# The order of token chunks in the projections of a head pair, and the place of one weight load

**Profiler page.** How to read it: one execution, slowest core, us unless ns; L and a number is a source line. 1 busy time by engine, 2 the same in 40 slices (tenths; PEclk the granted TensorE clock), 3 DMA queues, 4 the chain that set the end, 5 groups by cost and what they waited for, 6 DMA issues and landing times.

```text
span 3271.1 us, 83338 instructions; the slowest of 8 cores (3240.0 to 3271.1 us)
## 1 busy us (share of the span) xinstructions
PE 3018.0 (92%) x34274; PEld 1845.9 (56%) x34274; DVE 636.8 (19%) x1105; ACT 2204.1 (67%) x2481; POOL 546.7 (17%) x581
## 2 busy tenths in 40 slices
PE   5689945999999999999999998888999999989998
PEld 3445522555555555555555554444777777766776
DVE  6721100111111111111111110445111111111111
ACT  6789945999999999999999999885111111111111
POOL 1000332000000000000000001112333333333332
PEclk9789977999999999999999999999999999999999
DMA  9856543667666656666665633113763664788210
GB/s 280 291 179 209 177 109 65 141 151 155 145 156 154 140 149 151 149 162 142 151 151 139 149 98 136 53 66 94 232 193 61 169 141 94 182 173 179 41 21 1
DMA packets 154410, 460.45 MB, mean 141 GB/s; under 512 B 85696, under 2 KB 85904, under 8 KB 112832
## 3 DMA queue, kind: packets, MB, share of 16 engines
q0 software_dynamic: 76256, 266.88, 35.5%
q1 hardware_dynamic: 77792, 188.24, 20.0%
HBM read 673.10 MB, written 174.67 MB: 259 GB/s over the span
## 4 chain that ended last, share of the span: by engine, by line
PE 80%; ACT 6%; DMA 5%; issue 4%; DVE 3%; POOL 1%; SPq 0%; DVEq 0%; POOLq 0%; ACTq 0%
PE psA L813 20%; PE psB L689 19%; PE psA L671 17%; PE psK L593 6%; PE psV L601 5%; ACT pt L892 5%; PE psB L834 5%; PE psV L834 2%; PE psK L834 2%; DMA xown<-xno 2%; DMA xst<-x 2%; PE psK L597 1%; POOL slot L474 1%; PE psK L746 1%; PE psV L746 1%
## 5 line engine op out<-in xcount | busy, mean ns | idle before, releaser
L892 ACT ACTIVATE pt<-psA 128x1024 bf16<-128x1024 f32 x2048 | 1908.3, 1053 | 139.6 <-PE psA L671 133.4
L689 PEld LDWEIGHTS psB<-vx,pt 128*128 128x128 bf16 x16384 | 613.7, 98 | 491.7 <-issue 491.6
L689 PE MATMUL psB<-vx,pt 128*128 128x65 bf16 x16384 | 861.2, 195 | 24.0 <-DVE cx L1193 18.7
L671 PE MATMUL psA<-qt,kt 64*128 64x512 bf16 x4096 | 802.9, 387 | 20.7 <-ACT pt L892 19.2
L813 PE MATMUL psA<-xtb,ring 128*128 128x256 bf16 x5888 | 653.3, 274 | 17.1 <-issue 14.6
L813 PEld LDWEIGHTS psA<-xtb,ring 128*128 128x128 bf16 x5888 | 578.8, 98 | 92.7 <-issue 18.3
L929 ACT ACTIVATE silb<-psA 128x512 f32<-128x512 f32 x184 | 109.9, 598 | 533.8 <-PE psA L813 533.8
L593 PE MATMUL psK<-xnTs,wqkv 128*128 128x512 bf16 x1024 | 371.3, 396 | 100.6 <-DMA bvr<-bv_r 82.8
L671 PEld LDWEIGHTS psA<-qt,kt 64*128 64x128 bf16 x4096 | 202.6, 92 | 416.7 <-issue 328.4
L520 POOL DMA_INDIRECT ring<-wsc,widx x276 | 275.7, 999 | 590.4 <-PE psA L813 341.5
L601 PE MATMUL psV<-wqkv,xnTs 128*128 128x128 bf16 x4096 | 368.2, 220 | 2.9 <-issue 2.9
(11 more groups left out here) (178 smaller groups left out, 1184.3 us busy)
## 6 DMA issues: line engine op xcount, KB each, us to landing
xnTs<-xnT SPq DMA_DIRECT2D x112, 1024.0 KB, 7.0
wsc<-gate_up POOLq DMA_DIRECT2D x64, 1024.0 KB, 9.2
xst<-x SPq DMA_DIRECT2D x64, 512.0 KB, 14.2
wsc<-down POOLq DMA_DIRECT2D x32, 1024.0 KB, 8.8
xnT<-xnTs SPq DMA_DIRECT2D x16, 1024.0 KB, 10.3
xs<-zero POOLq DMA_DIRECT2D x1, 11776.0 KB, 51.3
xre<-x SPq DMA_DIRECT2D x16, 512.0 KB, 3.6
out<-outst POOLq DMA_DIRECT2D x16, 512.0 KB, 3.4
```

Of the source, the lines that this page charges most:

```text
L671: mm = E.matmul(psA[:, o:o + 512], kt[p % 2][hh * 64:hh * 64 + 64, kc * 128:(kc + 1) * 128], qt_[p % 2][hh * 64:hh * 64 + 64, qb * 512:(qb ...
L689: mm = E.matmul(psB[:, hh * 512 + j * 65:hh * 512 + j * 65 + 65], pt[:, po:po + 128], vx[p % 2][:, vo:vo + 65], start=(kc == 0 and j == 0) ...
L892: E.activation(pt[:, (g % 4) * 1024:(g % 4 + 1) * 1024], psA[:, (g % 2) * 1024:(g % 2 + 1) * 1024], AF.Exp, bias=EXP_BIAS, scale=0.125).th ...
```

**Timings so far.**

| What | Value |
|---|---|
| Time, median of 3 runs | 3321.32 us (3263.89 to 3417.2) |
| Profiled execution | 3272.65 us |
| Its span, slowest core (core 7) | 3271.1 us |
| Spans of the 8 cores | 3240.0 to 3271.1 us |
| TensorE matmuls busy | 3018.0 us, 92% |
| ScalarE busy | 2204.1 us, 67% |
| Mean granted TensorE clock, core 7 | 0.972 |
| Core 7, 440 to 540 us: TensorE / ScalarE busy | 17.04 / 15.29 us of 100 |
| Core 7, 1000 to 1400 us: TensorE / ScalarE busy | 393.81 / 394.76 us of 400 |
| Core 0, 460 to 480 us: DMA | 1 GB/s |

**Computes.**

```
xn = layernorm(x)                                  # x: 2 x 8192 x 1024
q, k, v = xn @ Wq + bq, xn @ Wk + bk, xn @ Wv + bv # 16 heads of 64
ctx = softmax(q k^T / 8) v                         # over all 8192 tokens of the sequence
attn = layernorm(xn + ctx @ Wo + bo) * gamma + beta
ffn = sum over the top 2 of 8 experts:  prob * (silu(xn @ gate) * (xn @ up)) @ down
out = x + attn + ffn
```

**Change tried.** Each pair's preparation takes the chunks in an order of its own (ORDER): first the three that the preparation before it used last and that still lie in the three buffers, then the others. Only the 13 others are loaded (91 loads in place of 112); the counts of buffers and of semaphores follow from that. Queries are projected where a chunk below 4 comes up in that order. The third pair's weights (p = 0 in next_weights) are issued by POOL after the store of xno, in the first steps of attention, ahead of the zero fill and the scatters; the later pairs' weights stay where they were.

```diff
--- before.py
+++ after.py
@@ -72,7 +72,20 @@
     return out
 
 
-def side_work():
+def chunk_order():
+
+
+    out = [list(range(NCH))]
+    for _ in range(1, NP):
+        left = out[-1][-3:]
+        out.append(left + [c for c in range(NCH) if c not in left])
+    return out
+
+
+ORDER = chunk_order()
+
+
+def side_work(order):
 
 
 
@@ -80,7 +93,7 @@
     for c in range(NCH):
         v = [("v", c, (j, h)) for j in range(4) for h in range(2)]
         units += [("k", c, i) for i in range(DC)]
-        if c < OCH:
+        if order[c] < OCH:
             units += v[:4] + [("q", c, i) for i in range(DC)] + v[4:]
         else:
             units += v
@@ -92,7 +105,7 @@
     return at
 
 
-SIDE = side_work()
+SIDE = [side_work(order) for order in ORDER]
 
 
 TE = TQ - 4
@@ -118,19 +131,40 @@
 ACT_TAIL = tail_events([(("rstd", 0), 19)])
 
 
+def bank_use():
+
+    out = {}
+    for m in range(NP * NCH):
+        out[m, 0] = len(out)
+        if m >= NCH and ORDER[m // NCH][m % NCH] < OCH:
+            out[m, 1] = len(out)
+    return out
+
+
+GEN = bank_use()
+
+
 def gen_a(m, q):
 
 
-    p, c = m // NCH, m % NCH
-    if p == 0:
-        return c
-    return NCH + (NCH + OCH) * (p - 1) + (2 * c + q if c < OCH else OCH + c)
-
-
-def chunk_loads(m):
-
-    first = NCH + (m - NCH) % 3
-    return (m - first) // 3 + 1
+    return GEN[m, q]
+
+
+def load_of(m):
+
+
+    return (NCH - 3) * (m // NCH) + m % NCH
+
+
+def last_use(n):
+
+    return NCH * (n // (NCH - 3)) + n % (NCH - 3)
+
+
+def chunk_loads(n):
+
+    first = NCH + (n - NCH) % 3
+    return (n - first) // 3 + 1
 
 
 def build_program():
@@ -347,7 +381,8 @@
             return ctxb[:, n * D:(n + 1) * D] if n < TQ else xnb[:, (n % 3) * D:(n % 3 + 1) * D]
 
         def chunk(m):
-            return xnT[:, (m % 3) * DC * 512:(m % 3 + 1) * DC * 512]
+            sl = load_of(m) % 3
+            return xnT[:, sl * DC * 512:(sl + 1) * DC * 512]
 
         def chunk3(m):
             return chunk(m).rearrange("p (c n) -> p c n", c=DC)
@@ -382,17 +417,19 @@
                 for n in range(16 + 4 * c, min(20 + 4 * c, NT)):
                     load_tile(n)
 
-            for m in range(NCH, NP * NCH):
-                c = m % NCH
-                if m < 2 * NCH:
-                    E.wait_ge(d_st[c % 3], 16 * (c // 3 + 1))
-                if m - 3 < NCH:
-                    E.wait_ge(d_st[m % 3], 16 * ((m - 3) // 3 + 1))
-                    if m - 3 < OCH:
-                        E.wait_ge(t_q, m - 2)
-                E.wait_ge(t_k, gen_a(m - 3, 1 if (m - 3) % NCH < OCH and m - 3 >= NCH else 0) + 1)
-                E.wait_ge(t_v, m - 2)
-                E.dma_start(out=chunk(m), in_=d_xnT[c]).then_inc(d_xt[m % 3], 16)
+            for p in range(1, NP):
+                for k in range(3, NCH):
+                    m = NCH * p + k
+                    n, c = load_of(m), ORDER[p][k]
+                    if p < 3:
+                        E.wait_ge(d_st[c % 3], 16 * (c // 3 + 1))
+                    if n - 3 < NCH:
+                        E.wait_ge(d_st[n % 3], 16 * ((n - 3) // 3 + 1))
+
+                    used = last_use(n - 3)
+                    E.wait_ge(t_k, gen_a(used, 1 if (used, 1) in GEN else 0) + 1)
+                    E.wait_ge(t_v, used + 1)
+                    E.dma_start(out=chunk(m), in_=d_xnT[c]).then_inc(d_xt[n % 3], 16)
 
 
             E.wait_ge(t_pv, (NP - 1) * STEPS)
@@ -441,10 +478,20 @@
             E.dma_start(out=rcon[:], in_=d_rc).then_inc(d_pre, 16)
             load_weights(1)
 
+            def next_weights(p):
+
+                E.wait_ge(t_k, gen_a(NCH * p + NCH - 1, 0) + 1)
+                E.wait_ge(t_v, NCH * (p + 1))
+                E.wait_ge(v_v, NCH * (p + 1))
+                if p == 0:
+                    E.wait_ge(t_q, OCH)
+                load_weights(p + 2)
+
             E.wait_ge(a_nm, TQ)
             E.wait_ge(t_s, 1)
             E.dma_start(out=d_xno.rearrange("(t p) d -> p t d", p=128),
                         in_=ctxb[:].rearrange("p (t d) -> p t d", t=TQ)).then_inc(d_xn, 16)
+            next_weights(0)
             E.wait_ge(v_cst, 2)
             E.wait_ge(t_s, KC)
             E.dma_start(out=d_xs.rearrange("(p n) d -> p n d", p=128),
@@ -480,13 +527,8 @@
 
             k = 0
             for p in range(NP - 1):
-                if p + 2 < NP:
-                    E.wait_ge(t_k, gen_a(NCH * p + NCH - 1, 0) + 1)
-                    E.wait_ge(t_v, NCH * (p + 1))
-                    E.wait_ge(v_v, NCH * (p + 1))
-                    if p == 0:
-                        E.wait_ge(t_q, OCH)
-                    load_weights(p + 2)
+                if p and p + 2 < NP:
+                    next_weights(p)
                 while k < NPC and CAST_AT + CAST_EVERY * k < STEPS * (p + 1):
                     E.wait_ge(t_s, CAST_AT + CAST_EVERY * k + 1)
                     e, sub = k // NPIECE, k % NPIECE
@@ -695,11 +737,12 @@
                 p = g // STEPS + 1
                 if g % STEPS == 0:
                     E.wait_ge(d_w0[p % 2], 64 * (p // 2 + 1))
-                for kind, c, i in SIDE[g % STEPS]:
-                    m = NCH * p + c
+                for kind, k, i in SIDE[p][g % STEPS]:
+                    m = NCH * p + k
                     if kind == "k":
                         if i == 0:
-                            E.wait_ge(d_xt[m % 3], 16 * chunk_loads(m))
+                            if k >= 3:
+                                E.wait_ge(d_xt[load_of(m) % 3], 16 * chunk_loads(load_of(m)))
                             E.wait_ge(v_k, gen_a(m, 0))
                         mm = k_part(p, m, i)
                         if i == DC - 1:
@@ -950,13 +993,13 @@
                 E.bn_aggr(mv[:, 2 * n:2 * n + 2], stats[:, so:so + 12]).then_inc(v_ag, 1)
 
             def evacuate_k(m):
-                p, c = m // NCH, m % NCH
+                p, c = m // NCH, ORDER[m // NCH][m % NCH]
                 E.wait_ge(t_k, gen_a(m, 0) + 1)
                 E.tensor_scalar(out=kt[p % 2][:, c * 512:(c + 1) * 512], in0=psK[:], scalar1=bkr[:, p:p + 1],
                                 scalar2=None, op0=ALU.add).then_inc(v_k, 1)
 
             def evacuate_q(m):
-                p, c = m // NCH, m % NCH
+                p, c = m // NCH, ORDER[m // NCH][m % NCH]
                 E.wait_ge(t_k, gen_a(m, 1) + 1)
                 E.tensor_scalar(out=qt_[p % 2][:, c * 512:(c + 1) * 512], in0=psK[:], scalar1=bqr[:, p:p + 1],
                                 scalar2=None, op0=ALU.add).then_inc(v_k, 1)
@@ -1255,8 +1298,8 @@
                 if g >= 2 and (g - 2) % KC == KC - 1:
                     finish_block((g - 2) // KC)
                 if g < NSTEP - STEPS:
-                    for kind, c, i in SIDE[g % STEPS]:
-                        m = NCH * (g // STEPS + 1) + c
+                    for kind, k, i in SIDE[g // STEPS + 1][g % STEPS]:
+                        m = NCH * (g // STEPS + 1) + k
                         if kind == "k" and i == DC - 1:
                             evacuate_k(m)
                         elif kind == "q" and i == DC - 1:
```

**Estimate beforehand.** TensorE and ScalarE, nearly full in attention, bound it; 88 us of waits go, but starving during the slot scatter leaves core 7 near 3223 and core 0 near 3234 us, cores 0, 1, 3 setting 3235 us, between 3190 and 3285.

**Effect.** Faster: a run takes 0.8% less time than it did.

| | before | changed |
|---|---|---|
| Time, median of 5 runs | 3274.39 us (3263.89 to 3417.2) | 3247.37 us (3245.24 to 3506.28) |
| Ratio | | 0.992, interval [0.989, 0.995] |
| Spans, cores 0 to 3 | 3254.7 to 3262.7 us | 3176.6 to 3192.2 us |
| Spans, cores 4 to 7 | 3240.0 to 3271.1 us | 3224.3 to 3250.0 us |

In some executions one half of the cores runs at a lower granted clock; the medians of the table count them, every ratio and every other comparison leaves them out, so that three of the experiments have one whole execution each, and the rows shown for the weights alone and the order alone are of cores 0 to 3, the half that kept its clock.

The account below looks back on a forecast made before the run.

Parts of the forecast that it names:

- both waits: TensorE on core 7: 82.8 us for the third pair's weights at step 256, 5.5 us for the first chunk; both go.
- which cores set the end: Cores 1 and 3 stand like core 0, which gains about 19 + 6 us, ends near 3234 us; they set the time.
- the sum: Waits total 88 us by core 7; it keeps some 40 of 83, gaining about 43 + 5; core 0 about 19 + 6.
- the loading of instructions: Near step 256, probably starves while POOL scatters the slot table; core 0's TensorE stood once 24.71 us between two pieces.
- the chunk order: At pair starts, spares the chunk reload: 5.5 us wait on core 7 goes; twenty-one fewer 1 MB loads change little.
- The rival that was named: Starving is chance of core 0's position, or fewer chunk loads ease it: most of 88 us gained, about 3190 us; 0.25.

**Why the prediction held, and where its steps failed.**

**The main cause.** The change takes away 88 us of waits on core 7 (82.8 us for the third pair's weights, 5.5 us for the first token chunk), yet the kernel became only some 26 to 32 us faster. The rest is given back: while GpSimd issues its 32 indirect scatters of slot entries, TensorE's word to ScalarE that scores are done comes up to 37 us late, and the steps stand 43 to 46 us on the half of the chip that ends last. Before, the cores that waited for weights stood through the same time and it cost nothing more. With those scatters left out of the changed kernel it took 3206.56 us (one execution), 78 us under before and 42 under the change: the loss is theirs.

**Right: both waits end, and most of the gain does not reach the end.** The prediction said that core 7 would keep some 40 of its 83 us of standing and win 43. ScalarE's busy time between 430 and 530 us rose there from 16.75 to 56.39 us: 39.6 won, 43.6 still lost. But the same core lost 29.8 us more than before in the 110 us ahead of that, so its attention ended only 9 us earlier (last scores at 2241.8 and 2232.6 us); the other 19 of the 28 us that its span gained lie behind attention, and what won them isn't shown. That the total came as near as 3235 us forecast to 3247.37 measured is then luck in part: the forecast was near core 0's 3234 us, and core 0 ended at 3188.8, while core 7, forecast for 3223, ended at 3242.9.

**Wrong: which cores set the end.** It took cores 0, 1 and 3, which before showed both losses one after the other, for the slowest at 3234 us. They came to 3176.6 to 3188.8 us, with ScalarE busy 78.76 to 81.61 us in the stretch in which they had 32.64 to 36.85: their loss at the scatters was half of what it was. Core 6 ended last at 3250.0 us. In another profile of the same kernel the halves stood the other way round, cores 0 to 3 losing 42 to 53 us and ending last. Within each of the two sets of executions it stayed the same half. Which half loses more is then no property of its cores that the trace of before could tell; the sum should have given every core the larger loss.

**Missing from the sum: the token scatters.** Between 320 and 430 us, in which GpSimd scatters tokens in pairs some 6 to 10 us apart, core 6 of the changed kernel lost 26.8 us that it had not lost before, more than the 21.8 us that it won later, and core 7 lost 29.8. Each standing of over 1 us follows such a pair in the trace; on core 7 one pair was issued at 421.32 and 422.57 us and ScalarE then stood 4.19 us until 427.17. Cores 0, 1 and 3 of the kernel before had lost 9 to 12 us in the same stretch. In the other profile of the changed kernel cores 6 and 7 lost nothing there (ScalarE busy 109.61 and 109.27 of 110 us), so it isn't shown that the change brings this loss. That the token scatters are its cause is read from the traces only; no run without them was made.

**Wrong: the reason given, the loading of instructions.** In the kernel before, core 0 stood for 8 and for 25 us, ran on at 456.29 and 482.59, and was back in step at 489.41; yet between 444.5 and 492.5 us no packet of an instruction queue began. The DMA queues of that stretch (packets, MB, share):

```profile
q1 hardware_dynamic: 92, 0.62, 3.1%
q0 software_dynamic: 960, 0.03, 1.6%
```

An engine that starved for instructions could not have gone on without one. The Trainium skill (Runtime: NRT & Kernel Launch, "Instruction fetch mechanics") says that a sequencer fetches its instructions in blocks of 16 KiB over a DMA queue of its own; the trace agrees for one of its two instruction queues, 4.73 MB in 289 packets (the other: 0.60 MB in 73), and such a packet would be seen here. What is late is the signal, as these rows of the kernel before, core 0, show (ScalarE, then TensorE):

```profile
481.42 1.02 ACT L892 ACTIVATE pt<-psA 128x1024 bf16<-128x1024 f32 x1 [25.28 <-remote]
...
446.88 0.39 PE L671 MATMUL psA<-qt,kt 64*128 64x512 bf16 x2 [0.61 <-issue]
...
456.29 0.61 PE L671 MATMUL psA<-qt,kt 64*128 64x512 bf16 x2 [8.23 <-issue]
```

Scores run up to two steps ahead of their exponentials, so the exponential of 481.42 us uses the scores of 446.88, and those of 456.29 wait for the next one, at 488.25. ScalarE waited for nothing else than their signal; the profile's view can't name the releaser ("remote"), but the trace holds the signal, at 481.34 us, 34 us after these scores began. Between 600 and 1170 us, with no scatter near, every such signal on this core comes 0.4 us after its scores begin. The signals are not all that is late: from 485.57 to 488.06 us TensorE also stood 0.7 to 1.7 us at a time between matmuls of one group, which wait for no signal.

**Mis-sized: the chunk order.** It was counted as 5.5 us. With the new order alone, the weights still late, the kernel took 3250.17 us beside 3284.2 before; with the weights alone 3257.59 us. Both together, in four executions on the same chip, took 3248.37 us. The parts, 34 and 27 us, do not add up: the slot scatters' loss remains with either, and the slowest of 8 cores takes the worst of their draws (in one profile cores 0 to 2 ended at 3221 to 3226 us and core 3 at 3246.6). Of what the order alone wins beyond 5.5 us, 6 to 9 us show between 1000 and 1800 us: there ScalarE of cores 0 to 3 is busy 792.8 to 794.3 us with the order alone and 785.2 to 786.6 with the weights alone. The rest is open, and the 34 us rest on one execution.

**The rival that was named,** that most of the 88 us would be won near 3190 us, failed for the change, and nearly came true (3206.56 us) once the slot scatters were left out.

**Open:** by what way GpSimd's scatters delay TensorE's signals. The size of the entry isn't it on the half that ends last: with entries of 128 bytes for 8 that half still stood 40 to 46 us. Nor is it only the burst: issued one by one behind the weight casts, the same scatters cost 2 to 4 us each, and the kernel was 1.5% slower than before; whether by the same way is open too, since the DMA engines were then busy 0.92 of the stretch in place of 0.63.

**What to carry to other kernels.**

A wait can stand in front of another loss that runs at the same time; before counting it as gain, look at a core that was not in that wait during the same stretch, and give its loss to every core. When an engine stands for "issue" or an unnamed releaser, compare the producer's start with the consumer's (count the buffers between them, to take the right producer), and look at what other engines issue in that time. Here a step chain that hands over every microsecond ran badly beside a queue of indirect scatters: leaving them out was worth more (42 us) than the whole change, and spreading them behind the weight casts made it worse.

**What the runs showed of the hardware.**

- While GpSimd issued indirect scatters (0.96 to 0.98 us each), TensorE's completions reached ScalarE up to 37 us after their scores began (452.77 and 490.10 us, core 6 of the changed kernel), with the DMA engines moving 1 GB/s, and VectorE as late (453.35 and 490.24); ScalarE's completions reached TensorE in 0.15 us in the same stretch. On core 0 of the kernel before, 600 to 1170 us, away from the scatters, TensorE's signal came 0.4 us after the scores began.
- The standing also costs clock: on core 6 of the changed kernel the granted clock was 0.50 between 460 and 480 us (the lower level, 1.2 GHz), when TensorE was busy 1.81 us of 20, and 0.60 in the 20 us behind it; scores then follow each other in 1.5 us (491.27, 492.79), where steps take 0.9 us at the full clock.
- One half of the chip lost 42 to 53 us to the same 32 scatters, the other 16 to 29, and between two sets of executions of the same kernel the halves changed places; within a set they did not.
